# Another order of the three products of a bank in the inner chunks of a linear layer in split precision

**Profile.** The page is one execution under the profiler, slowest core; times in us unless marked ns, Lnnn a source line. Parts: engine busy times, 40 slices in busy tenths (PEclk is TensorE's granted clock), DMA queues, the critical chain, the costliest instruction groups (busy, mean ns, idle before and its releaser), DMA issues.

```text
span 1273.3 us, 18081 instructions
## 1 busy us (share of the span) xinstructions
PE 1257.9 (99%) x6938; PEld 1145.5 (90%) x6938; DVE 704.3 (55%) x1023; ACT 286.9 (23%) x532; POOL 104.7 (8%) x81
## 2 busy tenths in 40 slices
PE   9999999999999999999999999999999999999998
PEld 8999999999998888889999989988888888778887
DVE  5443443444456444444433567898645444698886
ACT  4111122111122000121111233343312222322222
POOL 0000010000000000000000011100000000042323
PEclk9999999999999999999999999999999999999999
DMA  6676764566768777766877874554668878966661
GB/s 207 212 256 244 256 229 145 195 233 234 290 215 287 253 247 239 255 240 205 284 237 260 289 251 149 178 187 149 224 244 294 291 261 280 354 236 231 238 224 73
DMA packets 94232, 298.51 MB, mean 234 GB/s; under 512 B 10162, under 2 KB 19426, under 8 KB 94178
## 3 DMA queue, kind: packets, MB, share of 16 engines
q1 hardware_dynamic: 94178, 297.86, 67.4%
HBM read 201.33 MB, written 97.01 MB: 234 GB/s over the span
## 4 chain that ended last, share of the span: by engine, by line
PE 94%; DVE 3%; DMA 1%; issue 1%; SPq 0%; ACT 0%; DVEq 0%
PE acc L1892 28%; PE acc L1899 23%; PE acc L1885 19%; PE acc L2066 4%; PE acc L2068 4%; PE acc L2070 4%; PE acc L2036 2%; PE acc L2035 2%; PE acc L2037 2%; PE acc L2004 1%; PE acc L1945 1%; PE acc L2006 1%; PE acc L2010 1%; PE acc L2012 1%; PE acc L2014 1%; PE acc L2008 1%
## 5 line engine op out<-in xcount | busy, mean ns | idle before, releaser
L1899 PE MATMUL acc<-w_lo,x_hi 128*128 128x320 f32 (+2 forms) x1664 | 544.8, 340 | 0.0
L1892 PE MATMUL acc<-w_hi,x_hi 128*128 128x352 f32 x1152 | 357.9, 324 | 0.9 <-ACT w_hi L1038 0.8
L1892 PE MATMUL acc<-w_hi,x_lo 128*128 128x352 f32 (+1 forms) x1152 | 354.1, 321 | 0.0
L1899 PEld LDWEIGHTS acc<-w_lo,x_hi 128*128 128x128 f32 x1664 | 310.3, 188 | 21.3
L1892 PEld LDWEIGHTS acc<-w_hi,x_hi 128*128 128x128 f32 x1152 | 214.4, 189 | 1.6 <-DVE w_hi L1336 1.6
L1892 PEld LDWEIGHTS acc<-w_hi,x_lo 128*128 128x128 f32 x1152 | 214.6, 189 | 0.0
L1030 ACT ACTIVATE x_hi<-pool 128x1024 fp32r<-128x1024 f32 x78 | 82.5, 1057 | 527.8 <-PE acc L1899 337.9
L1885 PE MATMUL acc<-w_hi,x_hi 128*128 128x512 f32 x512 | 196.1, 393 | 0.0
L1885 PE MATMUL acc<-w_hi,x_lo 128*128 128x512 f32 x512 | 196.0, 393 | 0.0
L1304 DVE TENSOR_TENSOR x_lo<-pool,x_hi 128x1024 fp32r<-128x1024 f32 x78 | 95.3, 1221 | 70.4 <-ACT x_hi L1030 70.4
L1885 PEld LDWEIGHTS acc<-w_hi,x_hi 128*128 128x128 f32 x512 | 95.6, 187 | 22.2
(11 more groups left out here) (135 smaller groups left out, 1617.9 us busy)
## 6 DMA issues: line engine op xcount, KB each, us to landing
pool<-xT SPq DMA_DIRECT2D x154, 512.0 KB, 5.2
pool<-wT SPq DMA_DIRECT2D x40, 512.0 KB, 4.6
out<-pool SPq DMA_DIRECT2D x36, 512.0 KB, 2.8
w_sums<-pool SPq DMA_DIRECT2D x32, 512.0 KB, 4.5
s_sums<-pool SPq DMA_DIRECT2D x32, 512.0 KB, 7.3
pool<-s_sums SPq DMA_DIRECT2D x32, 512.0 KB, 6.3
w_raw<-w_sums SPq DMA_DIRECT2D x30, 512.0 KB, 6.2
b_stack<-b_stacks SPq DMA_DIRECT2D x64, 200.0 KB
```

What stands on the lines that cost most here:

```text
L1892: return nc.tensor.matmul(acc[j][:, o, low:high], xs, w_hi[:, s, base + o * COLS_A + low:base + o * COLS_A + high], start=(k == 0 and part ...
L1899: return nc.tensor.matmul(acc[j][:, o, low:low + n], x_hi[:, j, k], w_lo[:, slot(ph, k), first:first + n], start=False, stop=end and (ph n ...
```

**Old kernel.**

| what | value |
|---|---|
| profiled execution | 1275.05 us, span 1273.3 us |
| TensorE matmul | 1257.9 us busy (99%), 6938 matmuls |
| TensorE weight load | 1145.5 us busy (90%), 6938 loads, 187 to 189 ns each in the single-level phases |
| VectorE, ScalarE, GpSimd | 55%, 23%, 8% busy |
| granted TensorE clock | full in every stretch read |
| the chain that ended last | PE 94%; lines 1892 28%, 1899 23%, 1885 19% |
| line 1892, high x, idle before | 0.9 us, on the weights' high part |

**Task.**

```python
# x: 32 x 128 x 2048, itok: 32 adapter numbers, base_weight: 2048 x 2048
result = jnp.einsum('bsd,od->bso', x, base_weight) + base_bias
A = lora_A_w[adapter_ids]             # 32 x 16 x 2048
Bw = lora_B_w[adapter_ids]            # 32 x 2048 x 16
h = jnp.einsum('bsd,brd->bsr', x, A)
lora_out = jnp.einsum('bsr,bor->bso', h, Bw)
return x + (result + lora_out)
```

**Patch.** In chunks 1 to 6 of the looped tiles, `by_turns` replaces `by_banks`. The first bank takes high x, high x on the low weights, low x; the second low x, high x on the low weights, high x; the third, where there is one, goes like the first. The wait for the weights' low part stands behind the first matmul of the chunk; in `by_banks` it stands behind the second. Chunks 0 and 7 and the first two tiles of a phase stay as they were.

```diff
+            def by_turns(ph, j, k):
+                for n, piece in enumerate(pieces(ph, j)):
+                    o = piece[0]
+                    if n == 0:
+                        bank_hi(ph, j, k, 0, o)
+                        pe.wait_ge(w_lo_done, UNITS_BEFORE[ph] + k + 1)
+                        bank_lo(ph, j, k, piece)
+                        mm = bank_hi(ph, j, k, 1, o)
+                    elif n == 1:
+                        bank_hi(ph, j, k, 1, o)
+                        bank_lo(ph, j, k, piece)
+                        mm = bank_hi(ph, j, k, 0, o)
+                    else:
+                        bank_hi(ph, j, k, 0, o)
+                        bank_lo(ph, j, k, piece)
+                        mm = bank_hi(ph, j, k, 1, o)
+                return mm
+
...
-                mm = by_parts(ph, j, k) if isinstance(tile.i, int) and tile.i == 0 else by_banks(ph, j, k)
+                if isinstance(tile.i, int) and tile.i == 0:
+                    mm = by_parts(ph, j, k)
+                else:
+                    mm = by_turns(ph, j, k) if 0 < k < KC - 1 else by_banks(ph, j, k)
```

**Forecast.** TensorE was taken to set the end, busy for 1257.9 of 1273.3 us. About 1,092 added equal pairs at 0 each summed to 0 us, so no change: 1275.0 us, range 1272.5 to 1278.0.

**Outcome.** The edit hardly moved the run time (+0.21%).

Over 22 runs each, the changed kernel takes 1279.64 us (1276.44 to 1282.52) and the kernel before 1276.76 us (1273.71 to 1278.86): the ratio is 1.0021, 95% interval 1.0014 to 1.0029, so about 2.7 us slower. The forecast was no change at 1275.0 us. The larger sample of the kernel before is itself 1.9 us above the median of the first three runs.

The account below looks back on a forecast made before the run.

Parts of the forecast that it names:

- Equal x parts save nothing: In all chunks the change touches: about 1,092 added neighbouring matmuls sharing a part of x are worth 0 each.
- So the sum is 0: Over the loops touched: the same matmuls reordered, no instruction removed, about 1,092 added equal pairs at 0, total 0 us.
- The strongest way to end slower: Low-part wait behind one matmul, not two: a 0.188 us load showing past 0.16 us in 420 chunks, 12 us, ending 1287.
- The side: Whole kernel: ending slower, against no change or faster; slower was given a chance of 0.04.

**Why the prediction was wrong.**

The main cause of the 0.21% (1279.64 against 1276.76 us) is the place of one product. The change moved each bank's product with the weights' low part from the third place to the second. With that and the wait that belongs to it moved, and each bank still taking high x before low x, the kernel took the same 1.0021 (1.0011 to 1.0030) of the time before, chunk for chunk like the changed kernel.

- *Equal x parts save nothing.* The prediction read this from the old order, where the last matmul of a bank and the first of the next share a part of x and start no closer. That was right: with the low product in the middle, chunks with five equal pairs in nine matmuls take 1428.6 ns and chunks with three take 1428.6 ns; with the low product last, steady chunks with two and with three take 1420 ns.
- *So the sum is 0.* This step failed. From "an equal pair saves nothing" the prediction went on to "a new order of the same matmuls costs nothing", and so took a matmul's step to depend on its columns alone: the order itself stood in the sum at nothing, and no row was given for that. The step depends also on the order in which the matmuls run. In the three-bank phases a chunk went from 1420.1 to 1428.6 ns in one tile of a pair and from 1422.2 to 1432.4 ns in the other, 0.6 to 0.7%. In the two-bank phases chunks within the new order keep 1373.3 ns, and the price is paid where old and new order meet, about 40 ns in a tile of 11 us; with the new order in all chunks of a tile it was gone, while the three-bank chunks stayed at 1427 and 1433 ns. Over the five phases' loops that adds up to 3.0 us with the low product's place alone changed and to 3.7 us in the changed kernel's trace, whose waits for the adapter's columns in one phase were 0.7 us longer.
- *The rows were too coarse for the question.* They showed starts to 0.01 us and one step at a time, 0.16 and 0.23 us before and after. A loss of 1 ns in 160 is 0.6% of a phase, and shows only in a whole loop (159.15 to 159.88 us) or in a count of matmuls in a long stretch (952 to 947 in 150 us).
- *The strongest way to end slower* was given as the earlier wait for the weights' low part, 12 us if it let a load show. With that wait alone moved the ratio was 1.0002 (0.9993 to 1.0011), and without it the new order was as slow (1.0018). The side was right by chance, the mechanism wrong.
- *The range*, 1272.5 to 1278.0 us, had only three runs of the kernel before behind it, 1274.55 to 1278.86 us. The median of 22 runs of that kernel is 1276.76 us, so about 1.8 of the 4.6 us between forecast and result are the level it started from, and about 2.9 the change. The change alone, 0.21%, lies within the 0.5% either way that was given a chance of 0.90; from the forecast's own level it would have ended at about 1277.9 us, just inside the range.

The difference of the two profiled spans, 3.6 us, isn't the change's price either: the loops give 3.7 us, the untouched second-level phase gave 1.8 us back, and a spell at 1.2 GHz behind an idle stretch of 4.7 us added 1.6 us. Kernels with the old pace show that spell as well, and 36 of 38 other timed runs of the kernel before had a mean granted clock below 1, so it is no effect of the change.

Why the place of a product matters is not settled. It isn't the wait, which cost nothing in the third place, in the second or left out (1420.1, 1420.1 and 1420.2 ns). It isn't the added pairs. It isn't the order of the narrow widths either: in the changed kernel's order of widths, with the low product last, steady chunks took 1420 and 1413 ns. One description of the cause is left beside the place: with the low product in the middle, a bank's two products with the weights' high part, which stream the same columns, no longer follow each other. An order with the low product first would tell the two apart; it wasn't run. Nor was it tried whether the place of the weights' low part in memory plays a role.

**What to carry to other kernels.**

In a stretch where one engine is busy to the end, a new order of the same instructions is not free by default: measure the length of a whole loop pass, not single steps, since half a per cent is about 1 ns in a matmul. Where two orders meet, measure the seam too: with two banks the seams between two orders were the whole loss, and with three banks the new order without seams was slower still (160.21 against 159.88 us for a loop). And before a range is drawn as narrow as 0.2%, compare it with the scatter of more than three runs.

**What the runs showed of the hardware.**

- A matmul of 512 columns starts 228.9 ns after the one before (1373.3 / 6), 15.6 ns above its columns' 213.3 ns at 2.4 GHz; the single steps go 228, 233, 226 round and round to 1 ns, in the old order and, away from the seams, in the new. The Trainium skill ("TensorE: Matmul & The Clock Gate", Back-to-back issue gap) gives about 2.5 ns above the columns for the isolated gap, and says that in a real stream load and matmul together set the spacing, at about 131 ns for 512 columns. By this trace, in a stream with a load for every matmul, the spacing isn't that short, and the excess above the columns is about six times the figure for the isolated gap.
- Where every steady three-bank chunk of a tile took the same time, it came out at 1413.3, 1420, 1426.7 or 1433.3 ns, in steps of 6.7 ns, the time of 16 columns at 2.4 GHz. The odd tiles of the kernel before go round 1436, 1417 and 1413 ns instead. Pass after pass the lengths are the same to 1 or 2 ns.
- The pace has a memory: the first chunk of an even tile, whose nine matmuls the change leaves as they were, takes 1419 ns behind an odd tile of the kernel before and 1439 ns behind one of the changed kernel.
- The clock fell to its lower level (1.2 GHz) behind the idle 4.7 or 4.8 us in eight of ten traces, and stayed at the upper one in two. The same page of the Trainium skill (What's actually happening) says that the clock follows how busy the engine has been, in windows that run free of the kernel. The traces agree in so far as the same idle stretch ends either way.
